# Two state-space stacks and a mixture of experts: the step size's small-exponential branch by a sigmoid, in full rows

### What does this kernel compute?

```python
dt = softplus(x_dt + bias)                 # the step size, 128 channels x 1024 tokens
dA = exp(dt[..., None] * A)                # 16 decays per channel (one in the first kind)
h  = dA_t * h + (dt_t * u_t) * B_t         # a scan over the tokens, for each of 16 states
y  = sum_n(h_n * C_n) + u * D
out = (y * silu(z)) @ out_w
# softplus(x) = max(x, 0) + log(1 + exp(-|x|))
```

### What was edited?

The step size needs log(1 + e) with e = exp(-|x|). Before, ScalarE gave e and Ln(1 + 2^-23 + e), and a polynomial e(3 - 1.5e + e^2)/3 served where e is small; VectorE took the smaller of the two, in four half-row instructions, two of which worked in a PSUM bank that ScalarE had filled with a Square. After, ScalarE gives twice a sigmoid, 2*sigmoid(-|x| - ln 2) = e/(1 + e/2), for small e, with a table load for Sigmoid and one back, then Exp and Ln(1 - 2^-23 + e), all over full rows; VectorE takes the larger of the two in one full-row instruction. Abs and Relu read both PSUM banks at once. The step size and its product with u are one full-row instruction each on GpSimd. The projections of the next block and their evictions stand one step sooner, Abs and Relu in step 7, where they were in steps 8 and 9; the decays' order is adapted (`ahead`), and the residual of blocks of the second kind moves from step 13 to 15. Within a step, ScalarE's order remains: `projected`, `silus`, `tables`, `scale`, the decays of `ahead`, `log_parts`.

```diff
 # GpSimd
-                dt_slots = (10, 11)
-                step_slots = (11, 12)
+                dt_slot, step_slot = 11, 12
...
-                        if left > 0 and s in dt_slots:
-                            step(q + 1, dt_slots.index(s))
-                        if left > 0 and s in step_slots:
-                            scaled_step(q + 1, step_slots.index(s))
+                        if left > 0 and s == dt_slot:
+                            step(q + 1)
+                        if left > 0 and s == step_slot:
+                            scaled_step(q + 1)
...
-                        if not first and s == (13 if (q + -1).m1 else 15):
+                        if not first and s == 15:
                             residual(q + -1)
 # ScalarE
-                ahead = {0: (1, 2), 1: (3,), 2: (4, 5), 3: (6,)}
-                ahead.update({s: (s + 2,) for s in range(5, NS - 2)})
+                ahead = {0: (1, 2), 1: (3, 4), 2: (5,)}
+                ahead.update({s: (s + 2,) for s in range(4, NS - 2)})
...
-                    if s in (8, 9):
-                        h = s - 8
+                    if s == 7:
                         bias = w[:, col["dt_b"]:col["dt_b"] + 1]
-                        act.wait_ge(ph.pre_mm, U * m.n + 7 + h)
-                        bank = banks[1 - h]
-                        if s == 8:
-                            act.wait_ge(ph.us, 2 * m.n + 2)
-                            if not m.m1:
-                                act.wait_ge(ph.bcx, m.n + 1)
-                        nc.scalar.activation(absx[:, h * HL:(h + 1) * HL], bank, ACT.Abs, bias=bias)
-                        nc.scalar.activation(relu[:, h * HL:(h + 1) * HL], bank, ACT.Relu, bias=bias).then_inc(ph.pre_ev, 1)
+                        act.wait_ge(ph.pre_mm, U_MM * (m.n + 1))
+                        act.wait_ge(ph.us, 2 * m.n + 2)
+                        nc.scalar.activation(absx, both_banks, ACT.Abs, bias=bias)
+                        nc.scalar.activation(relu, both_banks, ACT.Relu, bias=bias).then_inc(ph.pre_ev, 1)
...
                 def log_parts(m, s):
 
-                    if s in (8, 9):
-                        cols = slice((s - 8) * HL, (s - 7) * HL)
-                        act.wait_ge(ph.pre_ev, U * m.n + s - 1)
-                        nc.scalar.activation(expx[:, cols], absx[:, cols], ACT.Exp, scale=-1.0).then_inc(ph.ex, 1)
-                        if s == 8:
-                            wait(act, ph.poly, 4 * (m.n - 1) + 4)
-                            act.wait_ge(ph.ex, 2 * m.n + 1)
-                            nc.scalar.activation(qbank, expx[:, cols], ACT.Square, bias=half_b).then_inc(ph.poly_in, 1)
-                    if s in (10, 11):
-                        h = s - 10
-                        cols = slice(h * HL, (h + 1) * HL)
-                        act.wait_ge(ph.ex, 2 * m.n + h + 1)
-                        wait(act, ph.dt, 2 * m.n)
-                        nc.scalar.activation(logs[:, cols], expx[:, cols], ACT.Ln, bias=one_c).then_inc(ph.ln, 1)
-                        if s == 11:
-                            act.wait_ge(ph.poly, 4 * m.n + 2)
-                            nc.scalar.activation(qbank, expx[:, cols], ACT.Square, bias=half_b).then_inc(ph.poly_in, 1)
+                    if s == 8:
+                        act.preload_act_table_set(SIGMOID)
+                        act.wait_ge(ph.pre_ev, U_EV * (m.n + 1))
+                        if not m.m1:
+                            act.wait_ge(ph.bcx, m.n + 1)
+                        nc.scalar.activation(sig, absx, ACT.Sigmoid, bias=minus_ln2, scale=-1.0).then_inc(ph.sig, 1)
+                        act.preload_act_table_set(LN_EXP)
+                        wait(act, ph.dt, m.n)
+                        nc.scalar.activation(logs[:], absx, ACT.Exp, scale=-1.0).then_inc(ph.ex, 1)
+                        act.wait_ge(ph.ex, m.n + 1)
+                        nc.scalar.activation(logs[:], logs[:], ACT.Ln, bias=one_c).then_inc(ph.ln, 1)
 # TensorE: the convolution, then the two further projections (dt last)
-                    if s in (2, 3):
-                        h = s - 2
+                    if s in (1, 2):
+                        h = s - 1
...
-                    if s in (5, 6):
-                        h = s - 5
+                    if s in (4, 5):
+                        h = s - 4
...
-                    if s in (7, 8):
-                        h, o = s - 7, COLS[m.kind]["dt"]
+                    if s in (6, 7):
+                        h, o = s - 6, COLS[m.kind]["dt"]
 # VectorE
-                def step_size(m, j):
-
-                    h, j = divmod(j, 2)
-                    cols = slice(h * HL, (h + 1) * HL)
-                    ex, ln = expx[:, cols], logs[:, cols]
-                    if j == 0:
-                        dve.wait_ge(ph.ex, 2 * m.n + h + 1)
-                        dve.wait_ge(ph.poly_in, 2 * m.n + h + 1)
-                        nc.vector.scalar_tensor_tensor(out=qbank, in0=qbank, scalar=REST, in1=ex, op0=ALU.add, op1=ALU.mult).then_inc(ph.poly, 1)
-                    if j == 1:
-                        dve.wait_ge(ph.poly, 4 * m.n + 2 * h + 1)
-                        dve.wait_ge(ph.ln, 2 * m.n + h + 1)
-                        nc.vector.scalar_tensor_tensor(out=ln, in0=qbank, scalar=1.0 / 3.0, in1=ln, op0=ALU.mult, op1=ALU.min).then_inc(ph.poly, 1)
+                def log_part(m):
+
+                    dve.wait_ge(ph.ln, m.n + 1)
+                    dve.wait_ge(ph.sig, m.n + 1)
+                    nc.vector.scalar_tensor_tensor(out=logs[:], in0=sig, scalar=2.0, in1=logs[:], op0=ALU.mult, op1=ALU.max).then_inc(ph.log, 1)
...
-                mid_steps = {11: 1, 12: 3}
-                end_steps = {10: 0, 11: 2}
+                log_slot = 11
...
-                        if left > 0 and s in mid_steps:
-                            step_size(q + 1, mid_steps[s])
+                        if left > 0 and s == log_slot:
+                            log_part(q + 1)
                         states(q, s)
-                        if left > 0 and s in end_steps:
-                            step_size(q + 1, end_steps[s])
```

More of the change, by code:

```diff
@@ L1 @@
+import math
 from contextlib import ExitStack
@@ L28 @@
 LN_EXP = "natural_log_exp_and_others"
+SIGMOID = "sigmoid_and_others"
 SILU = "silu_and_others"
@@ L80, in decays @@
 def decays(m):
-    return (NS - 1) * m.n + -(NS - 2) * FIRST1 if m.m1 else m.n
+    return PLAIN * m.n + -(PLAIN - 1) * FIRST1 if m.m1 else m.n
 def over_scans(eng, body):
@@ L126, with plain_upto @@
 POOL_LINKS = 2
-OWN = 8
+OWNS = (8,)
+PLAIN = NS - len(OWNS)
+def plain_upto(s):
+    return s + 1 - sum(o <= s for o in OWNS)
 def fed(q, s):
[L132 to L138, removed]
+    return PLAIN * q.n + plain_upto(s)
+BELOW_ONE = 1.0 - 2.0 ** -23
+LN_2 = math.log(2.0)
 def build(nc, a, out):
@@ L164, in build @@
         cst = sb("cst", [P, 4])
-        eps_c, one_c, half_b, eps2_c = cst[:, 0:1], cst[:, 1:2], cst[:, 2:3], cst[:, 3:4]
+        eps_c, one_c, minus_ln2, eps2_c = cst[:, 0:1], cst[:, 1:2], cst[:, 2:3], cst[:, 3:4]
         gate_of = sb("gate_of", [P, E])
@@ L209, in build @@
             raw = sb("raw", [P, 3, L], to=st)
-            absx, relu, expx = raw[:, 0, :], raw[:, 1, :], raw[:, 2, :]
+            absx, relu, sig = raw[:, 0, :], raw[:, 1, :], raw[:, 2, :]
             dt = [sb(f"dt{p}", [P, L], to=st) for p in range(2)]
@@ L274, in build @@
         banks = (pbank, qbank)
+        both_banks = psum[:, 6:8, :].rearrange("p a b -> p (a b)")
         fbank, lbank, tbank = psum[:, 0, :], psum[:, 1, 0:2 * E * 4], psum[0:E * CH8, 1, 2 * P:3 * P]
@@ L323, in __init__ @@
                 self.c_in = [of(f"c_in{p}") for p in range(4)]
-                self.us, self.ex, self.ln = of("us"), of("ex"), of("ln")
+                self.us, self.sig, self.ex, self.ln = of("us"), of("sig"), of("ex"), of("ln")
                 self.m_mm, self.m_ev, self.sq, self.rstd, self.xp = of("m_mm"), of("m_ev"), of("sq"), of("rstd"), of("xp")
                 self.gsq, self.grs = of("gsq"), of("grs")
-                self.poly_in = of("poly_in")
                 self.b_row, self.own_b, self.own_a = of("b_row"), of("own_b"), of("own_a")
-                self.dbu, self.scan, self.y1, self.poly, self.dt, self.dtu = (
-                    of("dbu"), of("scan"), of("y1"), of("poly"), of("dt"), of("dtu"))
+                self.dbu, self.scan, self.y1, self.log, self.dt, self.dtu = (
+                    of("dbu"), of("scan"), of("y1"), of("log"), of("dt"), of("dtu"))
                 self.pads = of("pads")
@@ L336, in build @@
         ph = Scans()
-        U = 8
+        U_MM, U_EV = 8, 7
+        OWN_LOADS, OWN_INPUTS = ((2,), (4,))
         def g_par(s):
@@ L389, in load_pre @@
             def load_pre(m):
-                wait(sp, ph.pre_ev, U * ((m + -2).n + 1))
+                wait(sp, ph.pre_ev, U_EV * ((m + -2).n + 1))
                 carry_wait(sp, passed)
@@ L410, in block_rows @@
```

(172 more changed lines are left out.)

15 lines of the change are left out of this document (6 added, 9 removed).

### What does the profiler show before the change?

How to read it: one execution, slowest core, us unless ns; L and a number is a source line. 1 busy time by engine, 2 the same in 40 slices (tenths; PEclk the granted TensorE clock), 3 DMA queues, 4 the chain that set the end, 5 groups by cost and what they waited for, 6 DMA issues and landing times.

```text
span 4053.8 us, 39869 instructions
## 1 busy us (share of the span) xinstructions
PE 3457.0 (85%) x9296; PEld 1346.8 (33%) x9296; DVE 3789.8 (93%) x2774; ACT 2304.9 (57%) x2738; POOL 3278.0 (81%) x1850
## 2 busy tenths in 40 slices
PE   3889888899888888889888888888888888877888
PEld 1333333333333333333333333333333333332222
DVE  3999999999999999999999999999999999995556
ACT  2444344454666656666566666666666666644665
POOL 3888888999999998998899989999899899982000
PEclk8999999999999999999999999999999999998999
DMA  5555555655655555555555555555555555552322
GB/s 158 179 190 181 184 188 186 196 184 189 200 178 190 179 183 188 182 183 184 180 187 184 182 186 180 185 185 181 186 180 185 187 178 188 179 170 88 135 100 92
DMA packets 259275, 711.52 MB, mean 176 GB/s; under 512 B 56865, under 2 KB 75041, under 8 KB 259073
## 3 DMA queue, kind: packets, MB, share of 16 engines
q1 hardware_dynamic: 259200, 710.66, 53.0%
HBM read 654.24 MB, written 22.74 MB: 167 GB/s over the span
## 4 chain that ended last, share of the span: by engine, by line
issue 32%; DVE 26%; POOL 16%; PE 13%; ACT 9%; DMA 1%; DVEq 1%; SPq 1%; POOLq 0%; ACTq 0%
POOL prod L621 14%; DVE psum L1377 13%; DVE hst L1389 9%; PE psum L1091 4%; PE psum L1288 2%; DVE psum L1400 2%; ACT raw L849 2%; PE psum L1111 2%; ACT raw L850 2%; PE psum L1277 2%; ACT raw L879 2%; DVE hid L1501 1%; ACT logs L889 1%; PE psum L1244 1%; PE psum L1079 1%
## 5 line engine op out<-in xcount | busy, mean ns | idle before, releaser
L621 POOL TENSOR_TENSOR prod<-hst,c_sb 128x1024 f32<-128x1024 f32 x1024 | 2408.9, 2358 | 333.9 <-DVE hst L1389 304.4
L1389 DVE TENSOR_TENSOR_SCAN hst<-dA,psum 128x1024 f32<-128x1024 f32 x960 | 2194.2, 2286 | 28.9
L1091 PE MATMUL psum<-prod,ident 128*128 128x512 f32 x4096 | 1998.3, 611 | 41.4 <-POOL prod L621 40.8
L1377 DVE TENSOR_TENSOR psum<-dtu,psum 128x1024 f32<-128x1024 f32 x960 | 1160.5, 1209 | 3.1 <-POOL dtu L663 3.0
L781 ACT ACTIVATE dA<-dt,wpost 128x1024 f32<-128x1024 f32 x720 | 817.8, 1144 | 401.0 <-DVE hst L1389 376.3
L1091 PEld LDWEIGHTS psum<-prod,ident 128*128 128x128 f32 x4096 | 791.7, 195 | 751.2 <-issue 520.2
L1079 PE MATMUL psum<-bcp,select 128*128 128x512 bf16 x1920 | 588.7, 389 | 422.7 <-DVE hst L1389 406.8
L1079 PEld LDWEIGHTS psum<-bcp,select 128*128 128x128 bf16 x1920 | 139.7, 98 | 1142.5 <-DVE hst L1389 950.4
L1111 PE MATMUL psum<-xin,wpre 128*128 128x512 f32 (+1 forms) x960 | 395.1, 615 | 25.4 <-DMA xin<-R 23.2
L825 ACT ACTIVATE raw<-psum 128x512 f32<-128x512 f32 x128 | 75.9, 595 | 453.1 <-PE psum L1111 453.1
L1501 DVE TENSOR_TENSOR hid<-hid,gbc 128x1024 f32<-128x1024 f32 x128 | 152.7, 1222 | 116.8 <-ACT hid L1030 116.6
(11 more groups left out here) (159 smaller groups left out, 2463.7 us busy)
## 6 DMA issues: line engine op xcount, KB each, us to landing
c_sb<-bc_rows SPq DMA_DIRECT2D x1024, 512.0 KB, 3.8
b_row<-bc_rows SPq DMA_DIRECT2D x64, 512.0 KB, 4.8
gbc<-gate_rows SPq DMA_DIRECT2D x64, 512.0 KB, 7.1
xin<-stage SPq DMA_DIRECT2D x192, 128.0 KB, 3.7
wpre<-wall_dram_m SPq DMA_DIRECT2D x48, 322.0 KB, 4.1
xin<-R SPq DMA_DIRECT2D x64, 128.0 KB, 3.6
bc_rows<-rows SPq DMA_DIRECT2D x64, 128.0 KB, 4.3
wpre<-wall_dram_m SPq DMA_DIRECT2D x16, 386.0 KB, 4.3
```

The source lines that it names most:

```text
L621: nc.gpsimd.tensor_tensor(prod[g_par(s)][:], hst[s % 4][:], c_sb[s % 4][:], ALU.mult).then_inc(ph.prod, 1)
L1091: i = nc.tensor.matmul(ypsum[:, h, :], ident[:], prod[g_par(s)][:, h * HL:(h + 1) * HL], start=(s == 0), stop=(s == NS - 1))
L1377: nc.vector.tensor_tensor(bbc_flat[g_par(s)], dtu[q.par][:], bbc_flat[g_par(s)], ALU.mult).then_inc(ph.dbu, 1)
L1389: nc.vector.tensor_tensor_scan(hst[s % 4][:], dA[s % 4 if q.m1 else q.par][:], bbc_flat[g_par(s)], 0.0, ALU.mult, ALU.add).then_inc(ph.sca ...
```

### How fast was the old version?

| | |
|---|---|
| time, median of 3 runs | 4058.25 us (4055.66 to 4058.26) |
| profiled execution: time, span | 4055.74 us, 4053.8 us |
| granted TensorE clock, mean over the span | 0.971 |
| TensorE matmul busy | 3457.0 us (85%) |
| VectorE busy | 3789.8 us (93%) |
| ScalarE busy | 2304.9 us (57%) |
| GpSimd busy | 3278.0 us (81%) |
| from 900 to 3570 us (2670 us): VectorE, GpSimd, TensorE, ScalarE busy | 2648.6, 2435.2, 2321.7, 1659.0 us |

### What happened to the run time?

Change in run time: +2.4%.

| | before | after |
|---|---|---|
| time, median of 4 runs each | 4056.95 us | 4155.59 us (4154.08 to 4157.81) |
| ratio, 95% interval | | 1.0242 (1.0230 to 1.0254) |
| span of the profiled execution | 4053.8 us | 4156.0 us |
| VectorE busy | 3789.8 us | 3775.9 us |
| GpSimd busy | 3278.0 us | 3259.4 us |

The kernel became 98.6 us slower. VectorE's busy time is only 14 us lower, though the forecast took 97 us off it, and VectorE waits more. First the groups of VectorE after the change (columns as in the earlier trace rows): the one log instruction (L1389), which stands where the four of the earlier trace rows stood, and the product of each step (L1369), with its new idle time. In a row, the name psum marks an operand in PSUM; all other names in the rows of VectorE and GpSimd stand for operands in SBUF.

A forecast was written before the change was run, and what follows sets the result against it. VectorE was taken to set the pace in the scan stage, without gaps. Late decays +110 us, merged log instruction -79, idle time -15: +16 us, some 4072 us, range 4010 to 4105.

The forecast's parts named there:

- late decays: ScalarE, second-kind blocks: decays for steps 9 and 11 come 1.1 and 1.2 us late for VectorE; 48 blocks, +110 us.
- The price of the merged instruction: VectorE's one full-row log instruction costs 1.21 us, like the full-row product; 1.23 us saved per block, 79 us in all.
- Blocks of the first kind only gain: The 16 blocks of the first kind have no such late decays on ScalarE, so they only gain.
- The 15 us from idle time: VectorE: perhaps 15 us saved of the 37.9 us idle before the first of the four old half-row instructions.
- The rival, some 3970 us: Projections one step sooner let Abs start 2 us earlier, both decays in time: about 3970 us; faster had chance 0.26.

### Why the prediction got the direction and missed the size

The forecast was 16 us slower, from late decays less what the merged log instruction saves; 98.6 us were measured. The main cause is double, and each half was tested alone. ScalarE makes two of the 16 decays of a second-kind block too late, since Abs, Relu and the Sigmoid chain now stand ahead of them: 106.6 us of waiting on VectorE. And the merged log instruction reads both of its inputs from SBUF, so that it stands still until the GpSimd product under way has ended: 2.01 us on the mean in place of 1.22. With the decays made one step sooner and one of the instruction's inputs in PSUM, the kernel took 4006.5 us, 49.5 us less than the kernel before in the runs beside it (4055.97 us) and 149.1 us less than after the change. The kernels with that input in PSUM leave out the second half's sigmoid and use the first half's twice, with as many instructions of the same size on VectorE: they show what the placement costs, and are not finished versions.

- **The late decays were right.** The forecast was 110 us, as 48 blocks with 1.1 us lost ahead of step 9 and 1.2 us ahead of step 11. The trace after has 106.6 us in 94 waits, in an ordinary block 1.08 and 1.09 us. It came from the program order of one engine with time to spare: ScalarE was busy 57% of the span before and after. With only the decays from step 9 on made one step sooner, ahead of Abs and the Sigmoid chain, these waits were gone.
- **The price of the merged instruction failed.** The prediction took it at 1.21 us, from VectorE's product of the same size, and counted 1.23 us saved in each of the 64 blocks. That product reads one input from PSUM, as did the old log instructions; the new one reads both from SBUF. It took 2009 ns on the mean, from 1215 ns with GpSimd idle to 3157 ns; ordinary blocks showed 1.80 us in the second kind and 2.98 us in the first. There the duration is what was left of GpSimd's product (0.71 and 1.89 us) plus 1.09 us, and in all 61 blocks with a product under way the instruction ended 1.07 to 1.11 us after it. With the instruction reading one input from PSUM, all 64 took 1211 to 1225 ns and the kernel 4113.5 us, 42.1 us less. The term was short by 64 x (2009 - 1217) ns = 51 us; with one input in PSUM, 8 us of these went into longer waits for decays (114.4 us).
- **"Blocks of the first kind only gain" failed for the same reason.** Ordinary ones went from 55.98 to 56.63 us each; with one input in PSUM they went to 54.87 us. The saving by the merge alone is thus 1.11 us a block, not 1.23. Three blocks of the first kind did gain in the changed kernel, from 56.57 to some 55.47 us: in these the log instruction met at most 0.14 us of a GpSimd instruction's rest and took 1.22 us.
- **The 15 us from idle time were not there.** The prediction hoped to save that much of VectorE's idle time ahead of the old instructions. The 37.9 us idle ahead of the old first instruction were one wait of 37.1 us at the start, which remains, 42.9 us long. A column of idle time doesn't say in how many pieces it came; the list of waits does.
- **The rival, some 3970 us, did not come about.** It wanted Abs to start 2 us sooner, since the projections stand one step sooner, and both decays in time. But the full-row Abs needs the second half's projection, and that came when the first half's had come before: in one block of the second kind Abs began 3.3 us after the start of state 8's decay (2131.72 against 2128.41 us), as the old first Abs had (2138.50 against 2135.20 us).

Of the 84 us by which the forecast was too low, 51 are thus the held instruction, 15 the idle time that stayed, and 8 the smaller saving (64 x 0.12 us). The last 10 us are not assigned.

The gains don't add up, and that is the lesson of the runs. Earlier decays alone gave 49.0 us, one input in PSUM alone 42.1 us, both 149.1 us. While the decays were late, VectorE came to the log instruction when GpSimd's product was two thirds done. Once VectorE was in time, it met the product near its start and the instruction took 3.2 us (median) in place of 1.8: more than half of the 107 us went there. Earlier decays also push the Sigmoid chain back: with both edits Ln ends too late by some 0.2 us in 40 blocks and by 1.2 us in five.

The Trainium skill, in "SBUF — State Buffer", section "Who interferes with whom", says that a VectorE instruction with two SBUF inputs gets its second one through a read interface that it shares with GpSimd, and so contends with a GpSimd instruction that reads SBUF. By the page's section "SBUF: two separate sides", the one that starts first has the shared ports for its whole length, and the other is blocked wholly. This case's trace agrees, with 1.89 + 1.09 us for a log instruction behind a product, and 0.95 us for a GpSimd copy, otherwise 0.30 us at most, behind a log instruction.

### What carries over to other kernels?

Before an instruction's duration is taken from a row of another, compare where the inputs lie, not only shape and type: here the same size cost 1.2 us with one input in PSUM and up to 3.4 us with both in SBUF beside a busy GpSimd. On an engine with time to spare, ask what stands behind the new work in its program order and when that is wanted; moving the decays ahead of it removed all 107 us of waits, though only 49 us of time. And where two faults lie in one queue, mend both before judging either, since the first can hide the second's price.

### What was not expected of the hardware?

A VectorE instruction that GpSimd holds up shows no wait in the profile: it is busy for the whole time (1.80 us, 2.98 us, 3.21 us for about 1.09 us of its own), so VectorE's busy time rose to 3824.4 us in the kernel with the decays first, which did the same work as the changed one with 3775.9 us. The sign to look for is a duration that differs between equal instructions: 1215 to 3157 ns with two inputs in SBUF in the changed kernel, 1211 to 1225 ns with one.
